# A graph layer on 8192 nodes: the transposed half of the matrix re-loaded in wider regions, from another engine's queue

## The edit

1. `squares` now holds a region: 1024 columns of the panel, both odd blocks of two pairs at once, in four DMAs of 512 KB with pieces of 1 KB where they were 512 B. ScalarE issues them, on its own DMA queue, after unit 3 of each 16 units, for the region that comes next; the wait is on `col_t_done`, VectorE's last read of the buffer.
2. SyncE's queue keeps `even` and `odd`; they wait for the last reader of the buffer (`transposed`, `row_lo_done`) and no longer for `col_used`.
3. A partition holds four adjacent rows of a panel (`(n p q)` for `(n q p)`). So x, h and y of an even block move in pieces of 2 KB instead of 512 B, and the transpose of the even block reads its columns with a stride of four elements.
4. The order of the blocks follows the regions; the column sums are kept as a running total that VectorE adds to once a panel; the layer norm works in place; the last panel finishes its blocks in another order, in buffers that need no wait for earlier stores.

```diff
-    adj_panels = adj.rearrange("(n q p) j -> n p q j", p=P, q=Q)
-    adj_squares = adj.rearrange("(n i r) j -> n r i j", i=BW // S, r=S)
+    adj_panels = adj.rearrange("(n p q) j -> n p q j", p=P, q=Q)
+    adj_squares = adj.rearrange("(n b r q) j -> n r q b j", b=Q, r=S, q=Q)
...
-        squares = sb("squares", [P, BUFS, BW // S, P])
+        squares = sb("squares", [P, BUFS, BW // S, SPAN])
...
             def load_pairs(p, buf):
                 for m in range(PAIRS):
...
-                    wait(sp, col_used, before + Q + 1)
+                    wait(sp, transposed, HALF * p + Q * (m - 1))
                     sp.dma_start(even[:, slot], adj_panels[p][:, :, plain_col:plain_col + BW]
                                  ).then_inc(even_loaded[slot], 16)
...
-                    wait(sp, col_used, before + PAIR - 1)
-                    for a in range(Q):
-                        quad = quad_col + P * a
-                        sp.dma_start(squares[S * a:S * a + S, slot], adj_squares[p][:, :, quad:quad + P]
-                                     ).then_inc(squares_loaded[slot], 16)
...
-                    wait(sp, col_used, before + PAIR)
+                    wait(sp, row_lo_done, UNITS * p + PAIR * (m - 1))
                     sp.dma_start(odd[:, slot], adj_panels[p][:, :, quad_col:quad_col + BW]
                                  ).then_inc(odd_loaded[slot], 16)
...
-                return nc.tensor.transpose(tr[k // 2 % 2][:, P * t:P * t + P], source[:, P * tile:P * tile + P],
-                                           ident[:, :])
+                return nc.tensor.transpose(tr[k // 2 % 2][:, P * t:P * t + P],
+                                           source.rearrange("p (k c) -> p c k", c=Q)[:, tile, :], ident[:, :])
...
+            def load_region(p, j):
+
+                wait(act, col_t_done, HALF * p + 2 * Q * (j - 1))
+                first_col = REGION * QUAD_REGIONS[j]
+                for a in range(Q):
+                    quad = first_col + SPAN * a
+                    act.dma_start(squares[S * a:S * a + S, j % BUFS].rearrange("p (q b) w -> p q b w", b=Q),
+                                 adj_squares[p][:, :, :, quad:quad + SPAN]).then_inc(squares_loaded[j % BUFS], 16)
...
                     nc.scalar.activation(col_hi[:, slot, :], source, ACT.Copy,
-                                         accum_out=colsum[:, Q * c + tile, bass.ds(p, 1)]).then_inc(col_hi_done, 1)
+                                         accum_out=colsum[:, Q * c + tile, half:half + 1]).then_inc(col_hi_done, 1)
+                    if k % REGION_UNITS == 3 and k + REGION_UNITS < UNITS:
+                        load_region(p, k // REGION_UNITS + 1)
+                    elif k % REGION_UNITS == 3 and not last:
+                        load_region(p + 1, 0)
```

More of the change, by code:

```diff
@@ L62, in gnn_layer_kernel @@
     X_GROUPS = [(0, 2), (2, 4), (4, 6), (6, 8), (8, 12), (12, BLOCKS)]
+    PLAIN_REGIONS, QUAD_REGIONS = (0, 3, 4, 7), (1, 2, 5, 6)
+    REGION = 2 * BW
+    SPAN = REGION // Q
+    REGION_UNITS = 2 * PAIR
+    REGIONS = len(QUAD_REGIONS)
+    QUAD_TILES = TILES // 2
+    FINISHED_IN = {2: 0, 4: 2, 5: 1, 6: 4, 7: 3, 8: 6, 9: 5, 10: 8, 11: 7, 12: 10, 13: 9, 14: 12, 15: 11}
+    TAIL = (11, 13, 15)
+    FINISH_ORDER = list(FINISHED_IN.values()) + [13, 15, 14]
     assert D == P and PANELS == BLOCKS and PAIRS % BUFS == 0 and UNITS % RING == 0
-    adj_panels = adj.rearrange("(n q p) j -> n p q j", p=P, q=Q)
-    adj_squares = adj.rearrange("(n i r) j -> n r i j", i=BW // S, r=S)
+    assert sorted(FINISH_ORDER) == list(range(BLOCKS))
+    adj_panels = adj.rearrange("(n p q) j -> n p q j", p=P, q=Q)
+    adj_squares = adj.rearrange("(n b r q) j -> n r q b j", b=Q, r=S, q=Q)
     y_rows = nc.dram_tensor("y_rows", [N, D], F32, kind="Internal").ap()
@@ L72, in panel_rows, with plain, quad_rows, flat @@
     def panel_rows(rows_of, p):
-        return rows_of.rearrange("(n q p) d -> n p q d", p=P, q=Q)[p]
-    def quad_rows(rows_of, block_index, a):
-        return rows_of.rearrange("(n a m s) d -> n a s m d", a=Q, m=Q, s=S)[block_index, a]
+        return rows_of.rearrange("(n p q) d -> n p (q d)", p=P, q=Q)[p]
+    def plain(c):
+        return c % 2 == 0
     def block_of(b):
         m = b // 2
-        return 2 * m + (b + m) % 2
-    def plain(c):
-        return c % 2 == 0
+        return 2 * (PLAIN_REGIONS if plain(b) else QUAD_REGIONS)[m // 2] + m % 2
+    def quad_rows(rows_of, c, a):
+        region, half = QUAD_REGIONS[c // Q], c // 2 % 2
+        return rows_of.rearrange("(g a m s) d -> g a s m d", a=Q, m=2 * Q, s=S)[region, a][:, Q * half:Q * half + Q, :]
+    def flat(tiles):
+        return tiles.rearrange("p q d -> p (q d)")
+    def place(c):
+        return Q * (c // 2) + (0 if plain(c) else QUAD_TILES)
     ctx = ExitStack()
@@ L106, in gnn_layer_kernel @@
         ident = sb("ident", [P, P])
-        colsum = sb("colsum", [P, TILES, PANELS])
-        rowsum = sb("rowsum", [P, Q, BLOCKS])
+        colsum = sb("colsum", [P, TILES, 2])
+        coltotal = sb("coltotal", [P, TILES])
+        rowsum = sb("rowsum", [P, 2, Q, BLOCKS])
         even = sb("even", [P, BUFS, Q, BW])
         odd = sb("odd", [P, BUFS, Q, BW])
-        squares = sb("squares", [P, BUFS, BW // S, P])
+        squares = sb("squares", [P, BUFS, BW // S, SPAN])
         row_hi = sb("row_hi", [P, RING, BW], F32R)
@@ L119, in gnn_layer_kernel @@
         hp_lo = sb("hp_lo", [P, 2, Q, D], F32R)
-        chunk = sb("chunk", [P, 2, Q, D])
         rows = sb("rows", [P, Q, D])
         out1_sb = sb("out1_sb", [P, BW])
[L123 to L128, removed]
+        mean_var = out1_sb[:, 0:2 * TILES].rearrange("p (t v) -> p t v", v=2)
+        var_eps = out1_sb[:, 2 * TILES:3 * TILES]
+        std = out1_sb[:, 3 * TILES:4 * TILES]
+        rstd = out1_sb[:, 4 * TILES:5 * TILES]
+        stats = out1_sb[:, 5 * TILES:5 * TILES + 12 * Q].rearrange("p (t v) -> p t v", v=6)
+        newton = out1_sb[:, 6 * TILES:6 * TILES + 4 * Q].rearrange("p (n t) -> p n t", n=2)
         row_deg, row_max, row_safe, row_rdeg = (sb(n, [P, Q]) for n in ("row_deg", "row_max", "row_safe", "row_rdeg"))
-        col_deg, col_max, col_safe, col_rdeg = (sb(n, [P, 2 * Q]) for n in ("col_deg", "col_max", "col_safe", "col_rdeg"))
+        col_max, col_safe, col_rdeg = (sb(n, [P, TILES]) for n in ("col_max", "col_safe", "col_rdeg"))
         x_sb = acc2[:, :].rearrange("p (t d) -> p t d", d=D)
@@ L148, in gnn_layer_kernel @@
         y_stored = sem("y_stored")
-        y_loaded = [sem("y_loaded0"), sem("y_loaded1")]
-        out_stored = [sem("out_stored0"), sem("out_stored1")]
+        y_loaded = [sem(f"y_loaded{n}") for n in range(5)]
+        out_stored = sem("out_stored")
         ident_zeroed = sem("ident_zeroed")
@@ L202, in col_tile, with chunk_tile, y_sem, moves_until @@
             return 2 * (k // PAIR) + k % 2, k % PAIR // 2
[L204 to L214, removed]
-            if plain(b):
[L216 to L221, removed]
+        def chunk_tile(c):
+            if c == BLOCKS - 2:
+                return rows[:, :, :]
+            if c in TAIL:
+                return even[:, 0, TAIL.index(c), :].rearrange("p (q d) -> p q d", d=D)
+            return x_sb[:, place(c):place(c) + Q, :]
+        def y_sem(c):
+            return y_loaded[2 + TAIL.index(c) if c in TAIL else c % 2]
+        def moves_until(c):
+            return sum(1 if plain(e) else Q for e in range(c + 1) if y_sem(e) is y_sem(c))
+        def kept_tiles(b):
+            first = P * place(b)
+            if plain(b):
+                return acc2[:, first:first + BW]
+            half = b // 2 % 2
+            region = acc2[:, first - half * BW:first - half * BW + REGION].rearrange("p (m a s) -> p a m s", a=Q, s=S)
+            return region[:, 2 * half:2 * half + 2]
+        def as_kept(b, bank):
+            if plain(b):
+                return bank[:, :]
+            return bank[:, :].rearrange("p (a m s) -> p a m s", a=2, s=S)
         @block.sync
@@ L341, in project_chunk @@
             def project_chunk(c, bank=proj):
-                pe.wait_ge(acc2_added, BLOCKS * LAST + c + 1)
+                turn = FINISH_ORDER.index(c)
+                pe.wait_ge(acc2_added, BLOCKS * LAST + (c + 1 if plain(c) else Q * (c // Q) + Q))
                 pe.wait_ge(rows_added, LAST)
-                wait(pe, cols_added, min(c, BLOCKS - 2))
+                if bank is proj:
+                    wait(pe, cols_added, turn)
+                tiles = acc2[:, P * place(c):P * place(c) + BW]
+                tiles = tiles.rearrange("p (k c) -> p c k", c=Q) if plain(c) else tiles.rearrange("p (c k) -> p c k", c=Q)
                 for q in range(Q):
-                    t = Q * block_of(c) + q
-                    last = nc.tensor.matmul(bank[:, P * q:P * q + P], acc2[:, P * t:P * t + P], w_out_sb[:, :],
+                    last = nc.tensor.matmul(bank[:, P * q:P * q + P], tiles[:, q, :], w_out_sb[:, :],
```

(100 more changed lines are left out.)

79 lines of the change are left out of this document (42 added, 37 removed).

## The computation

```python
# x: 8192 x 128 float32; adj: 8192 x 8192 float32 (256 MB), sparse values stored densely
def _message(X, A, W):
    deg = jnp.sum(A, axis=1, keepdims=True)
    A_norm = A / jnp.where(deg > 0, deg, 1.0)
    return A_norm @ X @ W

h = jnp.maximum(_layernorm(x, axis=-1), 0.0)
x = x + _message(h, adj, W_in) + _message(h, adj.T, W_out)
```

## Baseline

| what | value |
|---|---|
| time, median of 3 runs | 1825.23 us (1818.85 to 1830.37) |
| the profiled execution: time, span | 1835.36 us, 1833.5 us |
| TensorE busy | 1721.9 us (94%), 8448 matmuls |
| GpSimd, ScalarE, VectorE busy | 1305.8, 1304.1, 1295.5 us (71% each) |
| DMA | 442.00 MB, 241 GB/s on the mean; 481847 packets, 350560 of them of 512 B to 2 KB or smaller |
| weight loads of the transposes (`LDWEIGHTS tr<-ident,even`) | 2048, 142 ns each |
| matmuls of the transposes (`MATMUL tr<-ident,even`) | 2048, 274 ns each |
| `squares` load | 512 DMAs of 256 KB, 5.4 us from issue to landing |
| SyncE's waits for `col_used` ahead of `even`, `squares`, `odd` | 746.5, 305.2, 65.1 us |

### One profiled run, no edit

The page is one execution under the profiler, slowest core; times in us unless marked ns, Lnnn a source line. Parts: engine busy times, 40 slices in busy tenths (PEclk is TensorE's granted clock), DMA queues, the critical chain, the costliest instruction groups (busy, mean ns, idle before and its releaser), DMA issues.

```text
span 1833.5 us, 34619 instructions
## 1 busy us (share of the span) xinstructions
PE 1721.9 (94%) x8448; PEld 1367.6 (75%) x8448; DVE 1295.5 (71%) x2258; ACT 1304.1 (71%) x4152; POOL 1305.8 (71%) x1030
## 2 busy tenths in 40 slices
PE   4787999989999899999999999999999989999887
PEld 3565777878788787877878788787878868787776
DVE  7895666767777677776777677776777757777776
ACT  4575776767777677776777677776777767777554
POOL 3565777767777677776777677776777767777554
PEclk9998999999999999999999999999999999999999
DMA  9999999989999899998999899998999989999995
GB/s 238 246 261 216 248 243 230 265 204 264 254 248 256 212 266 234 265 249 217 257 242 263 209 261 245 248 256 210 264 242 262 244 207 263 238 267 252 232 229 135
DMA packets 481847, 442.00 MB, mean 241 GB/s; under 512 B 16480, under 2 KB 350560, under 8 KB 481632
## 3 DMA queue, kind: packets, MB, share of 16 engines
q1 hardware_dynamic: 447840, 423.16, 93.7%
q10 hardware_dynamic: 33792, 16.39, 3.5%
HBM read 422.97 MB, written 16.52 MB: 240 GB/s over the span
## 4 chain that ended last, share of the span: by engine, by line
POOL 63%; issue 27%; DVE 4%; PE 2%; SPq 2%; DMA 1%; POOLq 1%; ACT 0%; DVEq 0%
POOL row_lo L309 63%; DMA squares<-in_adj 1%; DVE col_lo L748 1%; POOLq L308 1%; DVE col_t L731 1%; DVE chunk L612 1%; SPq L233 1%; DVE stats L574 0%; DVE newton L600 0%; SPq L270 0%; DVE newton L598 0%; PE out L402 0%; PE out L403 0%; PE out L404 0%; DVE h_lo L620 0%
## 5 line engine op out<-in xcount | busy, mean ns | idle before, releaser
L309 POOL TENSOR_TENSOR row_lo<-even,row_hi 128x512 fp32r<-128x512 f32 x512 | 658.3, 1296 | 260.0 <-ACT row_hi L503 259.4
L309 POOL TENSOR_TENSOR row_lo<-odd,row_hi 128x512 fp32r<-128x512 f32 x512 | 656.2, 1292 | 256.4 <-ACT row_hi L503 256.2
L323 PE MATMUL tr<-ident,even 128*128 128x128 f32 x2048 | 560.9, 274 | 39.5 <-DMA even<-in_adj 20.9
L514 ACT ACTIVATE col_hi<-tr 128x512 fp32r<-128x512 f32 x512 | 305.9, 597 | 376.2 <-PE tr L323 375.3
L748 DVE TENSOR_TENSOR col_lo<-tr,col_hi 128x512 fp32r<-128x512 f32 x512 | 352.8, 689 | 251.3 <-ACT col_hi L514 233.7
L748 DVE TENSOR_TENSOR col_lo<-col_t,col_hi 128x512 fp32r<-128x512 f32 x512 | 353.2, 690 | 235.3 <-ACT col_hi L514 235.3
L402 PE MATMUL out<-col_hi,h_hi 128*128 128x512 f32 x1024 | 451.3, 441 | 34.0 <-DVE col_lo L748 32.0
L404 PE MATMUL out<-col_hi,h_lo 128*128 128x512 f32 x1024 | 408.0, 398 | 0.0
L403 PE MATMUL out<-col_lo,h_hi 128*128 128x512 f32 x1024 | 405.2, 396 | 0.0
L731 DVE STREAM_TRANSPOSE col_t<-squares 128x512 f32<-128x512 f32 x512 | 366.8, 716 | 39.8 <-DMA squares<-in_adj 39.8
L503 ACT ACTIVATE row_hi<-even 128x512 fp32r<-128x512 f32 x512 | 320.2, 625 | 43.6 <-PE out2b L387 19.7
(11 more groups left out here) (69 smaller groups left out, 1695.4 us busy)
## 6 DMA issues: line engine op xcount, KB each, us to landing
even<-in_adj SPq DMA_DIRECT2D x128, 1024.0 KB, 5.8
squares<-in_adj SPq DMA_DIRECT2D x512, 256.0 KB, 5.4
odd<-in_adj SPq DMA_DIRECT2D x128, 1024.0 KB, 8.5
rows<-in_x ACTq DMA_DIRECT2D x16, 256.0 KB, 5.5
hp_hi<-h_hi_rows SPq DMA_DIRECT2D x15, 256.0 KB, 8.4
hp_lo<-h_lo_rows SPq DMA_DIRECT2D x15, 256.0 KB, 8.7
y_rows<-rows ACTq DMA_DIRECT2D x15, 256.0 KB, 5.7
acc<-in_x SPq DMA_DIRECT2D x8, 256.0 KB, 6.6
```

What stands on the lines that cost most here:

```text
L309: nc.gpsimd.tensor_tensor(row_lo[:, k % RING, :], row_tile(k), row_hi[:, k % RING, :].bitcast(F32), ALU.subtract).then_inc(row_lo_done, 1)
L323: return nc.tensor.transpose(tr[k // 2 % 2][:, P * t:P * t + P], source[:, P * tile:P * tile + P], ident[:, :])
L514: nc.scalar.activation(col_hi[:, slot, :], source, ACT.Copy, accum_out=colsum[:, Q * c + tile, bass.ds(p, 1)]).then_inc(col_hi_done, 1)
```

## A guess before measuring

TensorE was taken to set the pace where nothing is late, with DMA engines as full, delaying loads. From 1825 us: less 42 (late loads), 8 (start), 5 (last panel), plus 5 (issues) gave 1775 us, range 1740 to 1835.

## Measured

New time over old: 1.0292, so slower.

The kernel after the change takes 1876.65 us (median of 4 runs, 1874.7 to 1878.58), the kernel before it 1822.08 us on the same chip (4 runs, 1818.85 to 1830.37): a ratio of 1.0292, with a 95% interval of 1.0252 to 1.0333. The profiled execution has a span of 1876.8 us, where that of before had 1833.5 us.

The account below looks back on a forecast made before the run.

Parts of the forecast that it names:

- without its waits for stores: Last panel: without its waits for stores it was to give back 5 us.
- Late loads cost about 60 us between 230 and 1740 us, and 42 of them go: Middle: full DMA engines delay loads, about 60 us of waits; fewer packets and earlier loads take away about 42 us.
- Four issues make ScalarE 0.2 us late, 5 us in all: ScalarE: 64 times four added DMA issues, each four about 0.2 us late and within its idle time, 5 us in all.
- The counter-case of the prediction: Transposes on TensorE: 2048 strided weight loads, each 45 ns longer and exposed, add 92 us; slower by over 1% had chance 0.18.
- The start gives back 8 us: Start: bound by VectorE too, whose work stays, so of about 65 us missing there only 8 us come back.

## Afterwards

### Why the prediction was wrong

The forecast was 1775 us (1740 to 1835) for 1825 us before; measured were 1876.65 us for 1822.08, 2.9% slower.

**The main cause of the loss is the last panel's order of work.** There TensorE projects a finished block (multiplies it by the weights) into the one bank `proj`, a buffer for matmul results, and may do so only when VectorE has added the previous block's projection to its output. The kernel before projected a block at the start of a later block, behind VectorE's addition. The changed kernel projects in unit 2 and lets VectorE add in unit 3 of the same block, behind the split of that unit. So TensorE, which is in order and has no other work ahead of the projection, stands still each time. Two timelines of the kernel after show one round, VectorE's and then TensorE's:

```profile
1774.89 1.20 DVE L710 TENSOR_SCALAR col_max<-coltotal 128x4 f32<-128x4 f32 x1
...
1776.41 0.66 DVE L800 TENSOR_TENSOR col_lo<-col_t,col_hi 128x512 fp32r<-128x512 f32 x1
1776.99 1.12 DVE L772 SCALAR_TENSOR_TENSOR acc<-proj,col_rdeg,acc 128x128 f32<-128x128 f32 x4
```

```profile
1774.89 0.40 PE L432 MATMUL out<-col_hi,h_lo 128*128 128x512 f32 x1
1778.26 2.21 PE L376 MATMUL proj<-w_out_sb,acc 128*128 128x128 f32 x8 [2.96 <-DVE acc L772]
1780.26 0.42 PE L348 MATMUL tr<-ident,even 128*128 128x128 f32 x1
...
1782.18 0.41 PE L348 MATMUL tr<-ident,even 128*128 128x128 f32 x1
...
1784.80 0.27 PE L348 MATMUL tr<-ident,even 128*128 128x128 f32 x1
```

TensorE idles for 2.96 us until the addition ends. Between 1780 and 1783 us its granted clock is then 0.50 of full speed, and its transposes take 0.42 us where they take 0.27 us at full speed. There were 11 such waits, 41.0 us in all, and the last panel grew from 138.4 to 176.5 us: 38.1 of the 43.3 us by which the profiled span grew. With the projection put one unit later the waits fell by 19.4 us and the panel by 19.3 us. With the wait taken away (and the projected part of twelve blocks left out of the output) the panel took 150.9 us: 25.6 of the 38.1 us go. And this order alone, put into the kernel before, made it 1.26% slower (1.07 to 1.45%), with 31.5 us of the same waits. The prediction had the last panel as a gain of 5 us, "without its waits for stores". Those waits did go, and with them 14.0 us that TensorE had waited for GpSimd, which followed ScalarE, but only what the change removed was looked at, and not in which order two engines now use one bank.

The panel's matmuls are 615 before and after. Its 38.1 us are 26.8 us of waits (all of TensorE's there, 41.2 us for 14.4) and 11.3 us of slower work. An estimate of the latter: seven projections with strided weights, 1.90 us for 1.05 at full clock, make about 6 us (7 x 0.85), and the kernel before with only the order changed, which grew by 22.0 us for 17.1 us more of waits, puts about 5 us on the lower clock.

**"Late loads cost about 60 us between 230 and 1740 us, and 42 of them go": this step failed first, and it is the larger error of the forecast.** The forecast was a gain of 50 us and the span grew by 43.3 us; of these 93.3 us the middle makes 55.8 (-37 forecast with the issues, +18.8 measured), the last panel 43.1, and the start -5.6. The step took a full DMA (share 1.00) and a window with fewer matmuls for a proof of late loads. From 375 us on, before the change, the pairs inside a panel took 12.85 us one after another with those full DMA engines, and no engine waited for a load of the matrix. The matmuls were missing at the ends of panels, where an interval of 20.6 to 22.2 us came once in 16 pairs; the stretch from 340 to 450 us, by which the step was sized, holds one of 20.73 us. Late loads were real only ahead of 375 us: VectorE waited 16.2 us for `squares` there, and three intervals were 15.95 to 18.05 us long. They were worth at most about 10 us and not 60.

After the change the DMA share in the middle fell from 0.98 to 0.86, and from 375 us on no pair inside a panel became shorter. With the regions (the loads of `squares`) issued by SyncE the middle was 11.8 us shorter than before the change, 1502.6 us for 1514.4. Of these, 9.9 us lie ahead of the fourth panel's first load (375 us before the change), where the late loads had been. Behind it the two differ by only 1.9 us: the pairs inside a panel are 0.1 us longer, and the intervals at the ends are shorter, 13.86 us where they had been 14.6 to 14.9, and 19.7 to 20.8 where they had been 20.6 to 22.2. ScalarE's and VectorE's programs now loop over two panels instead of one, and their sums have two buffers; whether one of these shortened the ends was not tried.

**"Four issues make ScalarE 0.2 us late, 5 us in all": the mechanism was seen, the size was wrong, 30.6 us in the middle.** The issues do run beside two activations that are already dispatched. But the four taken as a model were stores of 64 KB, which lasted 1.8 us; the four of a region, 512 KB each, lasted 2.9 us and made the next activation 2.0 us late. The same panel of the kernel before had a worse case than the model, too: four loads of y of 64 KB, issued from 1742.90 to 1744.68 us with no activation beside them, and the next one began after 2.25 us of idle time. A pair with a region takes 13.8 to 13.96 us for 12.96. With the regions issued by SyncE every pair inside a panel took about 12.96 us and the middle was 30.6 us shorter. It would be about 50 us (0.9 us in each of 56 pairs), but 19 us of it came back at the ends of panels, where the intervals became longer again. What decides the length of those intervals was not found. The Trainium skill, DMA: Bandwidth & Descriptors, section "Issuing engines are not separate DMA queues", says that issuing from several engines saves only the sequencer's time for the issue, usually small beside the transfer. The traces agree for the middle: an issue took about 0.7 us of 8.1 us from issue to landing, and with all loads issued by SyncE no pair inside a panel was longer. They show the other side of it, too: this time now stood in a row of work that TensorE waits for.

**The counter-case of the prediction, 92 us from the stride of the transposes, named the right instruction and the wrong price.** It put 45 ns on each of 2048 weight loads and all of it on TensorE. The weight loads became 59 ns longer (142 to 201 ns), more than assumed, but they overlap matmuls. With adjacent columns read instead, the middle was 7.7 us shorter and the whole kernel not faster (1882.76 us), since its last panel ran at a lower clock (190.2 us for 176.5). The Trainium skill, SBUF — State Buffer, section "Door 1: The DMA port swizzle", says that an access which crosses into another line of 16 bytes pays a penalty; every element here lies in a line of its own, and the longer load agrees with that. The same note counts float32 as free to be strided up to four elements; a stride of just four was not free here, 201 ns for 142.

**"The start gives back 8 us" had the right direction and somewhat over half the size:** 13.6 us (180.7 to 167.1 us). With the regions issued by SyncE, behind the even block, 11.8 us of it were lost; whether by the order of the issues or by the shared queue stays open.

The sum by what was measured: -13.6 us in the start; in the middle +30.6 us for the issues, +7.7 us for the stride and -19.5 us for the rest (what is left over, if the two can be added; at most about 10 us of it are the late loads), which is +18.8; +38.1 us in the last panel; together 43.3 us. With both costs taken away, the wait in the last panel and the issues on ScalarE, the kernel took 1833.49 us, 1.0024 (1.0006 to 1.0042) of the time before. So the change held no gain of the size forecast behind its two costs: the start and the middle gave 16.3 us, and the last panel was still 14.1 us longer. The seven strided projections in it explain about 6 of these, and TensorE's waits, 19.2 us there for 14.4 before, another 4.8; the last 3 us are not settled.

### What to carry to other kernels

A DMA share of 1.00 doesn't say that loads are late: look for waits that a load ended, take the intervals between equal steps of the loop, and see whether any is longer than the shortest, and where, before giving a faster transfer a price. Where a change moves one engine's step in a program that others hand a buffer to, write down both engines' orders: a wait for something that the other engine does only later in the same step stalls an in-order engine each time. And DMA issues on an engine that computes are to be priced from issues of the same size, pieces and number (here 2.9 us for four), against the lead of that engine over the one that sets the pace.

### What was not expected of the hardware

- Issuing a DMA of 512 KB with pieces of 1 KB took an engine's queue about 0.6 to 0.7 us, on ScalarE (2.88 us for four) as on SyncE (2.97 us); the four stores of 64 KB took 1.83 us on ScalarE. The bytes alone do not set it: in the kernel before, four issues of 256 KB with pieces of 512 B took SyncE 1.93 us at the median and up to 7.24 us.
- A wait costs more than its length. After 3 us of idle time and one projection TensorE's granted clock fell to the lower of its levels (0.50, which is 1.2 of 2.4 GHz) from 1780 to 1783 us: a transpose took 0.42 us for 0.27. The clock of the last panel's windows was 0.88 to 0.98 after the change, but 0.74 to 0.87 in two variants of it with equally many such waits: with the regions issued by SyncE (42.4 us of waits, a last panel 15.0 us longer) and with adjacent columns in the transposes (40.4 us, 13.7 us longer). Why the clock fell lower in them is open.
- Strided weights cost an exposed projection much more than a transpose that is woven between long matmuls: a projection of eight matmuls took 1.90 us with a stride of four elements and 1.05 us without one, its weight loads 329 ns for 192 at the median.
- Some operations of VectorE on 128 x 4 elements took 1.16 to 1.20 us and others 0.17 us, the same line in the same panel (`col_max`, where seven of 16 took the longer time). All seven ended as an operation of GpSimd did that was running when they began, within 0.1 us; the other nine met none. It was not tried by itself.
